# First phase of a graph network: the add of eps to a batch's variances on VectorE

## The diff under test

VectorE adds eps to the variances of a batch, right behind the aggregates of the batch's last pair, and POOL keeps the power alone. VectorE's add waits for its own aggregates and for the power of the same batch one pass before (which reads the tile that is written); POOL's power waits for VectorE's add.

```diff
@@ POOL, x_power(i, b)
                 k, end = BATCHES[b]
                 c, d = 2 * k, 2 * end
-                pool.wait_ge(x_aggregated.sem, x_aggregated.at("first", i, end - 1))
-                nc.gpsimd.tensor_tensor(x_var[:, c:d], x_moments[:, c:d, 1], eps_w[:, 0:d - c],
-                                        ALU.add).then_inc(x_eps_in.sem, 1)
                 pool.wait_ge(*of_batch(x_eps_in, i, b))
                 nc.gpsimd.tensor_tensor(x_scale[:, c:d], x_var[:, c:d], minus_half[:, 0:d - c],
                                         ALU.pow).then_inc(x_powered.sem, 1)
@@ DVE
+            def x_add_eps(i, b):
+
+                k, end = BATCHES[b]
+                c, d = 2 * k, 2 * end
+                dve.wait_ge(x_aggregated.sem, x_aggregated.at("first", i, end - 1))
+                dve.wait_ge(*of_batch(x_powered, i, b, 1))
+                v.tensor_scalar(x_var[:, c:d], x_moments[:, c:d, 1], EPS, None, ALU.add).then_inc(x_eps_in.sem, 1)
+
@@ DVE, first_slot(i, k, main, before)
                 p = x_pair(i, k, 0)
                 if p is not None:
                     x_measure(p)
+                    if p[2] in (3, 6, 10, 13):
+                        x_add_eps(i, (3, 6, 10, 13).index(p[2]))
```

## What the kernel has to compute

```python
def _layernorm(x, axis=-1, eps=1e-05):
    m = jnp.mean(x, axis=axis, keepdims=True)
    v = jnp.var(x, axis=axis, keepdims=True)
    return (x - m) / jnp.sqrt(v + eps)

h = jnp.maximum(_layernorm(x, axis=-1), 0.0)
x = x + _L0_gnn_ref(h, edge_weight, src, dst)   # h @ W, W = 0 but for W[src, dst] = edge_weight (both under 256)
# three more layers of the same pattern, with gathers and segment sums along the edges
```

## Where the time went without the edit

| | |
|---|---|
| time, median of 3 | 4206.47 us (4205.41 to 4206.63) |
| profiled execution: its own time, its span | 4206.85 us, 4205.1 us |
| busy over the span: PE, DVE, ACT, POOL | 87%, 77%, 54%, 65% |
| first to last of the 56 power instructions | 398.1 to 882.7 us |
| busy from 600 to 750 us: PE, DVE, ACT, POOL | 140.52, 106.92, 94.72, 121.23 us of 150 |

### One profiled run, no edit

One profiled execution on the slowest core, in us unless ns is written; L12 is line 12 of the kernel. 1 busy time (PEld: TensorE's weight loads), 2 busy tenths in 40 slices (PEclk: granted clock), 3 DMA queues, 4 the chain that ended last, 5 costly groups with the idle time before them and its releaser, 6 DMA issues.

```text
span 4205.1 us, 76474 instructions
## 1 busy us (share of the span) xinstructions
PE 3651.8 (87%) x19345; PEld 2940.3 (70%) x19345; DVE 3249.7 (77%) x9593; ACT 2262.1 (54%) x5640; POOL 2733.6 (65%) x4487
## 2 busy tenths in 40 slices
PE   7995999966589994567997999999999999999998
PEld 6774777744378883445886877777878777777876
DVE  8998777758778884877884878787878778887877
ACT  6773666631123331112333777777767777777776
POOL 3443888867566643656663777777767777777775
PEclk9997999987889997778998999999999999999999
DMA  1001666646735536994443444445454444444443
GB/s 38 0 0 55 211 207 210 211 137 227 253 88 153 175 123 163 246 278 103 109 105 114 158 161 161 164 157 167 157 176 153 165 168 157 166 161 162 161 165 112
DMA packets 297107, 638.85 MB, mean 152 GB/s; under 512 B 86686, under 2 KB 176725, under 8 KB 280662
## 3 DMA queue, kind: packets, MB, share of 16 engines
q1 hardware_dynamic: 212374, 380.00, 26.7%
q0 software_dynamic: 84672, 258.17, 21.0%
HBM read 404.34 MB, written 233.72 MB: 152 GB/s over the span
## 4 chain that ended last, share of the span: by engine, by line
PE 25%; issue 21%; POOL 18%; DVE 15%; DMA 15%; ACT 4%; DVEq 1%; POOLq 1%; SPq 0%; ACTq 0%
DMA got<-table,node_now 12%; PE bank L1490 5%; PE bank L1377 4%; POOL left L759 3%; PE bank L1420 3%; POOL got L834 2%; POOL got L888 2%; PE bank L1211 2%; PE bank L1391 2%; POOL rstd L903 2%; PE bank L1415 2%; PE bank L1405 2%; PE bank L1478 2%; DVE left L2104 2%; DVE W_mask L1656 2%
## 5 line engine op out<-in xcount | busy, mean ns | idle before, releaser
L1490 PE MATMUL bank<-W_av,turned 128*128 128x256 f32 x3136 | 822.0, 392 | 2.0 <-DVE pre L2115 1.4
L1490 PEld LDWEIGHTS bank<-W_av,turned 128*128 128x128 f32 x3136 | 563.4, 196 | 119.7 <-issue 10.6
L888 POOL DMA_INDIRECT got<-table,node_now x392 | 465.9, 1189 | 143.9 <-issue 110.5
L1077 ACT COPY got<-bank 128x256 f32<-128x256 f32 x392 | 145.8, 372 | 705.2 <-PE bank L1420 674.5
L834 POOL DMA_INDIRECT got<-column,rec_land x294 | 334.6, 1138 | 193.9 <-issue 80.8
L1478 PE MATMUL bank<-ident,left 128*128 128x128 f32 x2352 | 316.8, 282 | 98.9 <-DVE left L2083 59.6
L1517 PE MATMUL bank<-W_head,hidden 128*128 128x256 f32 x1568 | 396.1, 382 | 4.5 <-ACT hidden L1114 4.5
L1312 PE MATMUL bank<-W_mask,rows 128*128 128x256 f32 x1568 | 380.4, 386 | 0.0
L1504 PE MATMUL bank<-turned,W_gcn 128*128 128x256 f32 x1568 | 372.9, 381 | 1.4 <-ACT turned L1095 1.4
L1478 PEld LDWEIGHTS bank<-ident,left 128*128 128x128 f32 x2352 | 266.9, 144 | 150.6 <-DVE left L2083 78.2
L2083 DVE TENSOR_TENSOR left<-left,got 128x512 f32<-128x512 f32 x392 | 270.1, 689 | 83.3 <-ACT left L1124 79.4
(11 more groups left out here) (242 smaller groups left out, 9716.4 us busy)
## 6 DMA issues: line engine op xcount, KB each, us to landing
got<-in_x SPq DMA_DIRECT2D x196, 256.0 KB, 3.0
out<-got SPq DMA_DIRECT2D x28, 1024.0 KB
rows<-out SPq DMA_DIRECT2D x28, 1024.0 KB, 6.4
out<-pre SPq DMA_DIRECT2D x28, 1024.0 KB
out<-got SPq DMA_DIRECT2D x28, 768.0 KB
state<-resid SPq DMA_DIRECT2D x21, 1024.0 KB
table<-got SPq DMA_DIRECT2D x21, 1024.0 KB
rows<-state SPq DMA_DIRECT2D x21, 1024.0 KB, 8.2
```

The costliest lines, as they stand in the source:

```text
L888: nc.gpsimd.indirect_dma_start(got[:, g, :], None, table, bass.IndirectOffsetOnAxis(ap=node_now[:, g, N_LAST:N_LAST + 1].bitcast(I32), axi ...
L1490: last = pe.matmul(o, turned[:, 2 * place + t, c * P:(c + 1) * P], weight[:, c, :], start=(c == 0), stop=(c == 1 and bias is None))
```

## Expected

The prediction took POOL's program order to bound the first phase; fourth and first batch keep 0.30 us each, 0.6 us a pass, 8.4 us over 14 passes. Likeliest 4198 us, 8.5 us less, range 4191 to 4204.

## Timing with the edit

Run time stayed within half a per cent, down by 0.33%.

| | before | after |
|---|---|---|
| median | 4206.55 us (4198.03 to 4208.10, 8 runs) | 4190.22 us (4186.04 to 4196.36, 8 runs) |
| profiled execution, span | 4205.1 us | 4188.0 us |

The ratio is 0.9967 with a 95% interval of 0.9956 to 0.9978: 9 to 19 us faster.

A forecast was written before the change was run, and what follows sets the result against it.

The forecast's parts named there:

- POOL sets the pace: First phase: POOL's program order sets the pace; between 430 and 870 us it waited for VectorE's aggregates only 3 times.
- Half of the adds are worth nothing: Third batch of a pass: what the second and third batch save is lost in a new wait of POOL.
- The sum of 0.6 us a pass: First phase: fourth and first batch keep 0.30 us each, over 14 passes 8.4 us.
- VectorE's 56 adds fall into its waits: First phase: the adds moved to VectorE fall into time in which it waits anyway.
- the way to 4224 us: VectorE's add, 0.32 us with its wait, delays TensorE in all 56 batches: 17.9 us added; chance of slower 0.03.
- the lower end: 4191 us, the range's lower end: POOL keeps nearly all of the 16.8 us.
- 16.8 us: First phase, the most there is to gain: 0.30 us from add to power, over 56 batches.
- POOL's three waits for VectorE: Between 430 and 870 us POOL waited for VectorE's aggregates 3 times only, 4.3 us in all.

## Review

### Why the prediction had the main mechanism right and the gain too small

**The main cause.** The first phase ran at the pace of POOL's program order, and POOL lost from it the adds of the first and fourth of the four batches of a pass. With the add taken off POOL for these two batches alone the kernel took 4188.0 us (ratio 0.9961, 0.9950 to 0.9972), with it taken off for the second and third alone 4206.4 us (1.0005, 0.9992 to 1.0018), and the full change took 4190.2 us against 4206.6 us. An undisturbed pass (no fall of TensorE's clock, no pause of POOL, not one of the first two) went from 34.83 to 34.27 us, over 13 passes 7.3 us.

**POOL sets the pace: right, but for the passes with a clock fall.** The prediction said that POOL's program order sets the pace, and that the rest waits for its powers. Before, POOL did not wait for VectorE in undisturbed passes, and VectorE waited for POOL's powers 56.6 us between 430 and 870 us; after, 36.8 us. The power stood 0.30 us behind the start of an add of 0.22 us, and it is these 0.30 us that left POOL.

**Half of the adds are worth nothing: right.** The prediction said that at the third batch POOL and VectorE arrive together, that the path aggregates, VectorE's add, power is as long there as the one it replaces, and that what the second and third batch save is lost in a new wait. From the first batch's power to the third's are 15.45 to 15.47 us in undisturbed passes before and 15.48 to 15.49 after, with a wait of POOL of 0.57 to 0.58 us for VectorE's sum that was not there. The aggregates ended 15.09 to 15.11 us behind the first batch's power in both, and from their end to the power are 0.36 us before and 0.38 after. With no add on either engine (eps left out) the wait was for the aggregates, the distance 15.19 us and the pass 34.02 us. The fourth batch and the next first kept 0.30 us each. The sum of 0.6 us a pass measured 0.56.

**VectorE's 56 adds fall into its waits: right, but for those of the third batch.** With VectorE adding and POOL adding too the kernel took 4206.4 us (1.0004, 0.9993 to 1.0014). At the third batch VectorE's add stands on the path to the power; with no add on either engine a pass is 0.25 us shorter. So the way to 4224 us, in which these adds delay TensorE, did not occur.

**What failed: the size, as the prediction took every pass for undisturbed.** It forecast 8.5 us; the ratio gives 9 to 19 us with 13.9 us in the middle, the medians give 16.3, and the median of 4190.22 us lies a little under the range's 4191. Nor is the reason that was given for the lower end what happened, that POOL keeps nearly all of 16.8 us. POOL's 7.3 us alone are 0.17% of the time, so that the gain came out clearly over 0.2% was in part luck. The term that was left out, put at nothing without a reason, is TensorE's clock. There was a sign of it: the prediction took POOL's three waits for VectorE, 4.3 us in all, as few enough to pass over, and each of them stands in a pass with a fall, of 36.2 us in place of 34.83. Before, TensorE stood 2.3 us in nearly every pass ahead of the first batch, since that batch's power is late. Behind 5 of these 13 waits the granted clock fell: to 0.50 of full from 474.80 to 476.90 us, and the eight matmul instructions of a pair's product that began at 473.85 took 2.94 us in place of 1.89. VectorE's statistics behind them then came late to the third batch, where POOL waited 1.42 us for them. A shorter POOL order shortens that wait to about 1.7 us, and the falls went from 5 to 1. They follow that wait and not the kernel's version: with the adds of the second and third batch alone taken off POOL it stayed at 2.3 us and the clock fell in 5 passes, and with the wait of before filled with multiplications that nothing reads there was no fall and the kernel took 4199.0 us (0.9988, 0.9978 to 0.9997), although POOL's order was that of before. The Trainium skill's page "TensorE: Matmul & The Clock Gate", Part 1, names two levels of TensorE's clock, 1.2 and 2.4 GHz; the trace agrees, with 0.50 of full from 474.80 to 476.90 us and 1.00 from 485.10 to 488.50 us.

The 13 passes from first batch to first batch took 461.3 us before and 449.2 after. Of the difference 7.3 us are POOL's order and 2.6 us the falls (three whole ones of 1.38 us before, less one of 1.52 us after). A fourth of before lies in a pass that a pause of POOL lengthened anyway, to 36.56 us; without a fall that pass took 36.55 us in two other kernels with POOL's order of before. The fifth lies in the last pass, outside the sum. The numbers of falls are those of one traced execution of each kernel. Some 2 us more lie in the first two passes and in that long one. The first pass, where the loads of x start, scattered from 36.4 to 37.4 us over runs with the same order, so these 2 us aren't told apart from chance.

**What stays open.** The first phase ended 12.3 us earlier in the trace, which is inside the interval of the whole. Why the clock fell behind some waits of 2.3 us and not behind others no run shows. The 4.8 us behind the phase are not explained, and lie inside the scatter: the rest of the kernel, the same code, took 3307.0 us in the trace before, 3302.2 after and 3296.5 to 3315.0 in the six others.

### What to carry to other kernels

When work is moved off the engine that sets the pace, go through every point of its order at which it meets another engine, and measure the slack there: the saving behind a point without slack counts, the saving ahead of it is lost in the next wait (here two of four adds gave all, the other two nothing). Look then at the engine that waited for the slow one: here TensorE's wait became 0.6 us shorter, and a clock fall behind it cost 1.4 us, so a shorter wait can be worth more than its length. So compare the pass times one by one, and not only a typical pass.

### What the hardware showed that had not been expected

- TensorE's clock fell after waits of little more than 2 us between stretches in which it was busy, and not each time: in the six traces without filling, from the second pass on, waits of 2.2 to 3.1 us ahead of a first batch were followed by slow multiplications in 19 of 38 cases, and the shorter waits there, up to 1.85 us, in none. A fall cost a pass about 1.4 us.
- A multiplication of a 128x128 with a 128x256 f32 tile shows as two matmul instructions in the trace: six of them were 12 instructions and took 2.75 us at a granted clock of 1.00.
- In one pass near the middle of the phase POOL paused about 2 us between a power and the next gather, with nothing in the profile that it waited for; the pause was there before and after. After the change:

```profile
577.14 1.36 POOL L778 TENSOR_TENSOR x_scale<-x_var,minus_half 128x6 f32<-128x6 f32 x1
580.49 1.11 POOL L759 DMA_INDIRECT left<-node_tab,left  x1 [1.99 <-issue]
```

The next pass was the one in which the clock fell after the change, behind a wait of TensorE of 2.46 us. The same stands in the traces with POOL's add gone from the first and fourth batch only and with no add at all: the pause in one pass, and in the next the only fall, behind a wait of 2.48 and 2.45 us.
